# A slot table made on chip and gathered rows instead of scattered slots in a routed-expert layer

### Which function is being tuned?

```python
def _expert(h, g, u, d):
    return jnp.einsum('...i,hi->...h', jax.nn.silu(h @ g.T) * (h @ u.T), d)      # 256 -> 704 -> 256
...
shared_out = _expert(x, sg, su, sd)
logits = x @ wr.T + rb
probs = jax.nn.softmax(logits, axis=-1)
scores, idx = jax.lax.top_k(probs, TOP_K)                                         # 2 of 7
scores = scores / scores.sum(axis=-1, keepdims=True)
w = jnp.sum(scores[..., None] * jax.nn.one_hot(idx, E_ROUTED, dtype=x.dtype), axis=-2)
out = shared_out
for e in range(E_ROUTED):
    out = out + w[..., e:e + 1] * _expert(x, rg[e], ru[e], rd[e])
...
h = h + _L0_attn_ref(_layernorm(h, axis=-1), L0_attn_Mq, L0_attn_Mk, L0_attn_Mv)
h = h + _L0_ffn_ref(_layernorm(h, axis=-1), L0_ffn_sg, ...)
```

### What does the change do?

The scatters, the slot buffer and its fill go. The normed rows are stored to DRAM by token. For each of the 38 columns of choices (2 choices x 19 tiles) a one-hot of the slot's lane (128 wide) and one of its half tile (50 wide), the second also multiplied by the token's id and by three parts of its weight, are made; TensorE multiplies and sums them into a table of 5 fields x 50 half tiles in one PSUM bank. From it VectorE makes the rows to gather, the rows to add to and the weights of every slot. Each slot tile is gathered by two indirect DMAs of GpSimd. 13 shared tiles, not 9, stand beside the front; the keys of nearly all stages are set anew. The last inner block, which has 64 of 128 rows, is done by two products instead of three in the routed tiles and in the shared tiles from the 14th on: the low half of the activations is put in the free 64 partitions, over a second copy of the weights. The routed gates no longer wait for the end of the shared tiles; the first routed down product does.

```diff
-SHARED_BESIDE = 9
+SHARED_BESIDE = 13
...
 def shared_key(t):
-    return 16.0 + 0.95 * t if t < SHARED_BESIDE else 25.0 + 0.45 * (t - SHARED_BESIDE)
+    return 12.525 + 0.8897 * t if t < SHARED_BESIDE else 24.068 + 0.5399 * (t - SHARED_BESIDE)
...
-            sp.dma_start(xg[:, t.slot, 0:SLOT_HALVES],
-                         xslot_d[t.k * ROUTED_TILE:(t.k + 1) * ROUTED_TILE, :].rearrange("(s p) d -> p s d", p=P)
-                         ).then_inc(xg_loaded[t.slot], 16)
+        def store_xn(t):
+            sp.wait_ge(xn_ready, t + 1)
+            sp.dma_start(rows_of(xn_d, t), xn[:, t % 2]).then_inc(xn_stored[t % 2], 16)
...
-        def clear_slots():
...
-            for half in range(SLOT_HALVES):
-                pool.dma_start(xslot_d.rearrange("(n s p) d -> s p n d", p=P, s=SLOT_HALVES)[half],
-                               zero_row[:, half].unsqueeze(1).to_broadcast([P, SLOT_TILES, SLOT_COLS])
-                               ).then_inc(slots_zero, 16)
...
-            pool.indirect_dma_start(xslot_d[:], bass.IndirectOffsetOnAxis(ap=pos[:, choice, t:t + 1], axis=0),
-                                    xn_all[:, t], None).then_inc(scattered, 16)
+        def low_weight_fields(c):
+            pool.wait_ge(hots_made, c + 1)
+            picks = range(CHUNK * c, min(CHUNK * c + CHUNK, PICKS))
+            for field in (3, 4):
+                last = nc.gpsimd.tensor_tensor(
+                    fields[:, c % 2, 0:len(picks), field], fields[:, c % 2, 0:len(picks), 0],
+                    part[:, field - 1, picks[0]:picks[-1] + 1].unsqueeze(2).to_broadcast([P, len(picks), HALF_TILES]),
+                    ALU.mult)
+            last.then_inc(low_fields, 1)
+        def gather(t):
+            if t.step == 0:
+                pool.wait_ge(table_ready, 1)
+                for stored, count in stored_counts(xn_stored, TILES):
+                    pool.wait_ge(stored, count)
+            if t.step >= 2:
+                pool.wait_ge(xT4_made, t.k - 1)
+            for half in range(SLOT_HALVES):
+                at = SLOT_HALVES * t.k + half
+                pool.indirect_dma_start(xg[:, t.slot, half], None, xn_d[:],
+                                        bass.IndirectOffsetOnAxis(ap=gather_at[:, at:at + 1], axis=0)
+                                        ).then_inc(xg_loaded[t.slot], 16)
...
-        pipeline(pool, SLOT_TILES, [(2, add_results), (0, slot_ids)], 0, True)
+        pipeline(pool, SLOT_TILES, [(0, later(gather)), (2, add_results), (0, slot_weights)], 0, True)
...
+                if q < 2:
+                    nc.scalar.activation(hT[:, t.slot, 0, 2 * q:2 * q + 2], blocks_of(prod[:, s], ROUTED_TILE), ACT.Copy
+                                         ).then_inc(hT_hi, 1)
+                else:
+                    nc.scalar.activation(hT[:, t.slot, 0, 4], prod[:, s, 0:ROUTED_TILE], ACT.Copy)
+                    nc.scalar.activation(hT[0:P // 2, t.slot, 0, 5], prod[0:P // 2, s, ROUTED_TILE:], ACT.Copy
+                                         ).then_inc(hT_hi, 1)
...
+        def hots(c):
...
+            picks = slice(CHUNK * c, min(CHUNK * c + CHUNK, PICKS))
+            n = picks.stop - picks.start
+            nc.vector.tensor_tensor(lane_hot[:, c % 2, 0:n], lanes[:].unsqueeze(1).to_broadcast([P, n, P]),
+                                    lane[:, picks].unsqueeze(2).to_broadcast([P, n, P]), ALU.is_equal)
+            next_step(nc.vector.tensor_tensor(
+                fields[:, c % 2, 0:n, 0], half_tiles[:].unsqueeze(1).to_broadcast([P, n, HALF_TILES]),
+                half_tile[:, picks].unsqueeze(2).to_broadcast([P, n, HALF_TILES]), ALU.is_equal))
...
+            nc.vector.tensor_tensor(fields[:, c % 2, 0:n, 2], fields[:, c % 2, 0:n, 0],
+                                    part[:, 1, picks].unsqueeze(2).to_broadcast([P, n, HALF_TILES]), ALU.mult
+                                    ).then_inc(hots_made, 1)
+        def read_table():
+            dve.wait_ge(table_filled, CHUNKS)
...
+        def fill_table(c):
+            pe.wait_ge(hots_made, c + 1)
+            pe.wait_ge(low_fields, c + 1)
...
+            for pick in range(CHUNK * c, min(CHUNK * c + CHUNK, PICKS)):
+                last = nc.tensor.matmul(banks[:, RANKED, TABLE_AT:TABLE_AT + TABLE], lane_hot[:, c % 2, pick - CHUNK * c],
+                                        fields[:, c % 2, pick - CHUNK * c].rearrange("p f n -> p (f n)"),
+                                        start=pick == 0, stop=pick == PICKS - 1, skip_group_check=True)
+            last.then_inc(table_filled, 1)
...
+                if q == 0 and t.step == 0:
+                    pe.wait_ge(sy_ready, TILES)
...
+                        else:
+                            for wp, rows in STACKED:
+                                last = nc.tensor.matmul(banks[:, 5 + half, 0:DIM],
+                                                        hT[0:rows, t.slot, 0, block, P * half:P * half + P],
+                                                        pieces(2, wp, slice(DIM * block, DIM * block + DIM), rows),
+                                                        start=False, stop=wp == 1, skip_group_check=True)
...
         pe.wait_ge(piece_ready, PIECES)
-        pe.wait_ge(pos_ready, 1)
-        pe.wait_ge(sy_ready, TILES)
```

More of the change, by code:

```diff
@@ L52 @@
 SLOT_HALVES = ROUTED_TILE // P
-SLOT_COLS = DIM + 2
-SLOT_ID, SLOT_WEIGHT = DIM, DIM + 1
+HALF_TILES = SLOT_TILES * SLOT_HALVES
+PICKS = TOP * TILES
+CHUNKS = 4
+CHUNK = -(-PICKS // CHUNKS)
+FIELDS = 5
+TABLE = FIELDS * HALF_TILES
+MIDDLE = ROWS // 2
+W_STEP = 4096.0
 NEVER = -3e38
 TAKEN = -1e30
-SHARED_BESIDE = 9
+SHARED_BESIDE = 13
 ROUTER_LAG = 6
@@ L232, in program @@
         ("best", [P, TILES], F32), ("best_code", [P, TILES], F32),
[L233 to L238, removed]
+        ("second", [P, TILES], F32), ("second_code", [P, TILES], F32), ("chosen", [P, 2, TILES], F32),
+        ("weight", [P, TOP, TILES], F32), ("pos", [P, PICKS], I32), ("lane_i", [P, PICKS], I32), ("half_i", [P, PICKS], I32),
+        ("lane", [P, PICKS], F32), ("half_tile", [P, PICKS], F32), ("part", [P, 4, PICKS], F32), ("part16", [P, 2, PICKS], F16),
+        ],
+        res_at)
+    (res, yos), _ = region(res_at, [("res", [P, 2, DIM], F32), ("yos", [P, 2, DIM], F32)])
     mqk32 = w_stage[:].rearrange("p s x -> p (s x)")[:, 0:DIM_BLOCKS * 2 * QK].rearrange("p (b x) -> p b x", b=DIM_BLOCKS)
@@ L368, in store_values, with load_values, stage @@
             sp.dma_start(rows_of(v_d, t), v0[:, t % 2]).then_inc(v_stored[t % 2], 16)
[L370 to L383, removed]
+        def load_values(image):
+            pair, b = image // 2, image % 2
+            def stage(g):
+                if image == 0:
+                    if g == 0:
+                        sp.wait_ge(vbd_zero, 1)
+                    if g >= 2:
+                        sp.wait_ge(o_made, 2 * (g - 1))
+                first = (GROUP_IMAGES * g + image) * TOKENS
+                for stored, count in stored_counts(v_stored, (first + TOKENS - 1) // P + 1):
+                    sp.wait_ge(stored, count)
+                sp.dma_start(vbd[64 * b:64 * b + TOKENS, g % 2, pair, :, b, :],
+                             v_d[first:first + TOKENS, :].rearrange("t (g d) -> (t g) d", d=VAL)
+                             .rearrange("(h k) d -> k h d", k=TOKENS)).then_inc(vbd_loaded[g % 2], 16)
+            return stage
         def store_attention(pair):
@@ L514, in low_hidden @@
             return stage
[L516 to L532, removed]
@@ new lines, in _ @@
+        in_order((TILES, tile_key, [(-0.805, power(aggr1, mv1, sd1, r1, root1, eps1)),
+                                    (0.438, power(aggr2, mv2, sd2, r2, root2, eps2)), (0.795, gain),
+                                    (1.036, power(aggr3, mv3, sd3, r3, root3, eps3)),
+                                    (5.932, add_attention), (6.082, power(aggr4, mv4, sd4, r4, root4, eps4))]),
+                 (GROUPS, group_key, [(0.967, shares)]),
+                 (TILES, shared_key, [(0.361, low_hidden(0)), (0.464, low_hidden(1))]),
+                 once(-0.500, widen_shift), once(2.958, zero_values), once(2.237, zero_slack),
+                 once(2.735, zero_products),
+                 (CHUNKS, lambda c: 26.5 + 0.3 * c, [(-2.412, low_weight_fields)]),
+                 once(26.834, lambda: gather(FIRST_ROUTED)))
@@ L559, in add_results, with slot_weights @@
             for half in range(SLOT_HALVES):
[L560 removed]
+                pool.indirect_dma_start(out[:], bass.IndirectOffsetOnAxis(
+                                            ap=add_at[:, SLOT_HALVES * t.k + half:SLOT_HALVES * t.k + half + 1], axis=0),
                                         yo[:, t.slot, half], None, compute_op=ALU.add).then_inc(added, 16)
[L563 to L564 removed]
+        def slot_weights(t):
+            if t.step == 0:
+                pool.wait_ge(table_ready, 1)
             if t.step >= 2:
[L566 to L571 removed]
+                pool.wait_ge(y_out, t.k - 1)
```

(79 more changed lines are left out.)

221 lines of the change are left out of this document (114 added, 107 removed).

### Where does the old version spend its time?

How to read it: one execution, slowest core, us unless ns; L and a number is a source line. 1 busy time by engine, 2 the same in 40 slices (tenths; PEclk the granted TensorE clock), 3 DMA queues, 4 the chain that set the end, 5 groups by cost and what they waited for, 6 DMA issues and landing times.

```text
span 812.5 us, 19932 instructions
## 1 busy us (share of the span) xinstructions
PE 706.2 (87%) x7398; PEld 608.7 (75%) x7398; DVE 411.9 (51%) x892; ACT 349.6 (43%) x628; POOL 265.7 (33%) x381
## 2 busy tenths in 40 slices
PE   3588978899999999996569965999999999999992
PEld 2367766688878898985457954888888888888882
DVE  5477645455766655465676632444444444344431
ACT  3345333344455653456454420344344344443441
POOL 1334343233343332332318570132233223323322
PEclk9799868878899998897988995999999999999997
DMA  6343379324223221136656722222322232223212
GB/s 191 129 124 119 86 223 201 89 86 133 76 80 96 66 79 61 39 103 217 225 185 209 209 100 84 39 42 41 52 39 46 45 52 39 41 50 49 40 16 26
DMA packets 67221, 77.69 MB, mean 96 GB/s; under 512 B 25732, under 2 KB 58284, under 8 KB 67028
## 3 DMA queue, kind: packets, MB, share of 16 engines
q1 hardware_dynamic: 56340, 58.08, 24.2%
q0 software_dynamic: 10816, 18.71, 12.3%
HBM read 45.88 MB, written 30.89 MB: 94 GB/s over the span
## 4 chain that ended last, share of the span: by engine, by line
PE 64%; POOL 8%; DVE 8%; DMA 7%; SPq 5%; issue 4%; ACT 3%; DVEq 1%; ACTq 0%; POOLq 0%
PE banks L1308 22%; PE banks L1325 12%; POOL xslot_d L538 5%; PE banks L1135 5%; PE banks L1087 5%; PE banks L1153 5%; PE banks L1200 4%; SPq L381 3%; PE banks L1169 3%; DMA w_stage<-in_pieces 2%; PE banks L1243 2%; DMA attn_d<-ob 1%; PE banks L1270 1%; PE banks L1077 1%; DMA xslot_d<-xn_all,pos 1%
## 5 line engine op out<-in xcount | busy, mean ns | idle before, releaser
L1308 PE MATMUL banks<-xh,expert_w 128*128 128x256 f16 x1650 | 194.3, 274 | 4.0 <-issue 4.0
L1308 PEld LDWEIGHTS banks<-xh,expert_w 128*128 x1650 | 160.3, 98 | 28.3 <-issue 9.5
L560 POOL DMA_INDIRECT out<-yo,ids x50 | 77.6, 1552 | 163.6 <-ACT yo L749 156.0
L1325 PE MATMUL banks<-expert_w,hT 128*128 (+1 forms) x900 | 113.2, 272 | 2.1 <-DVE hT L1030 2.1
L1325 PEld LDWEIGHTS banks<-expert_w,hT 128*128 128x128 f16 (+1 forms) x900 | 85.3, 97 | 18.0 <-issue 7.9
L727 ACT ACTIVATE silu<-banks 128x512 f32<-128x512 f32 x75 | 44.8, 597 | 118.2 <-PE banks L1308 118.2
L1200 PE MATMUL banks<-xTs,expert_w 128*128 128x128 f16 x1254 | 86.8, 234 | 8.1 <-DVE yos L934 4.2
L1200 PEld LDWEIGHTS banks<-xTs,expert_w 128*128 128x128 f16 x1254 | 81.3, 106 | 11.9 <-issue 8.6
L1014 DVE SCALAR_TENSOR_TENSOR prod<-banks,silu 128x512 f32<-128x512 f32 x50 | 34.6, 692 | 97.7 <-ACT silu L727 97.7
L1030 DVE TENSOR_TENSOR hT<-prod,hT 128x512 f16<-128x512 f32 x75 | 51.9, 692 | 53.0 <-ACT hT L736 53.0
L1135 PE MATMUL banks<-xnT,mqk 128*128 128x152 f16 x768 | 67.3, 248 | 11.7 <-DVE prob L867 9.3
(11 more groups left out here) (146 smaller groups left out, 936.7 us busy)
## 6 DMA issues: line engine op xcount, KB each, us to landing
w_stage<-in_pieces SPq DMA_DIRECT2D x24, 768.0 KB, 6.0
pix<-in_patches SPq DMA_DIRECT2D x19, 384.0 KB, 3.8
xslot_d<-zero_row POOLq DMA_DIRECT2D x2, 3225.0 KB, 24.3
xg<-xslot_d SPq DMA_DIRECT2D x25, 258.0 KB, 2.7
h_d<-h SPq DMA_DIRECT2D x19, 128.0 KB, 3.1
v_d<-v SPq DMA_DIRECT2D x19, 128.0 KB, 3.0
vbd<-v_d SPq DMA_DIRECT2D x64, 38.0 KB
attn_d<-ob SPq DMA_DIRECT2D x32, 76.0 KB
```

Source lines behind the costliest of these rows:

```text
L560: pool.indirect_dma_start(out[:], bass.IndirectOffsetOnAxis(ap=ids[:, t.slot, half:half + 1], axis=0), yo[:, t.slot, half], None, compute_ ...
L1308: last = nc.tensor.matmul(banks[:, bank, ROUTED_TILE * block:ROUTED_TILE * block + ROUTED_TILE], pieces(d, wp, slice(cols + P * block, col ...
L1325: last = nc.tensor.matmul(banks[:, 5 + half, 0:DIM], hT[0:rows, t.slot, hp, block, P * half:P * half + P], pieces(2, wp, slice(DIM * block ...
```

### How fast was the old version?

| | before |
|---|---|
| median of 3 runs | 812.16 us (811.16 to 814.45) |
| the profiled execution: time / span | 814.51 us / 812.5 us |
| mean granted TensorE clock | 0.914 |
| TensorE busy | 706.2 us (87%), 7,398 matmuls |
| VectorE / ScalarE / GpSimd busy | 411.9 / 349.6 / 265.7 us |
| DMA moved | 77.69 MB, mean 96 GB/s |
| fill of the slot buffer | 2 transfers of 3,225 KB, 24.3 us to landing |

### Faster or slower?

New time over old: 0.9633, so faster.

| | before | after |
|---|---|---|
| median | 811.64 us (5 runs, 810.27 to 814.45) | 780.33 us (5 runs, 779.26 to 786.46) |
| ratio after / before | | 0.9633, 95% interval 0.9606 to 0.9659 |
| profiled execution: time / span | 814.51 / 812.5 us | 786.46 / 784.6 us |
| TensorE busy | 706.2 us | 698.2 us |
| router's choice begins (VectorE's first operation of the ranking) | 415.0 us | 406.4 us |

A forecast was written before the change was run, and what follows sets the result against it. The prediction took the stretch between front and routed experts as bound by the scatters, and the routed stage by TensorE. It summed 812 - 20 (earlier routed start) - 6 (stacked half block) = 786 us, range 772 to 801.

The forecast's parts named there:

- Where the kernel was bound: Between front and routed experts: TensorE nearly empty from 481 to 501 us, waiting on 38 GpSimd scatters, 43.4 us.
- The front would end 12 us late: Front: four added shared tiles cost TensorE some 22 us, gaps absorb part; routing begins about 12 us late, near 427.
- VectorE's path to the table is the longer one, 49 us: After the front: VectorE's routing arithmetic, one-hots, fields, small operations and interleaved work outlast TensorE's path, 427 + 49 is 476 us.
- Five more microseconds from the table to the first routed product: After VectorE's path ends at 476 us: gather, transposes and splitting, so routed tiles begin at about 481 instead of 501.
- The two products saved in each slot tile give 6 us: Routed stage, TensorE-limited: stacking takes 2 of 36 down products from each of 25 tiles, 50 x 126 ns is 6 us.

### Why the total was right and three of its terms were not

The measured time, 780.3 us, lies 5.7 us below the forecast of 786, in the range. That it lies so near is luck: three misses cancel. Counted in the profiled executions (814.5 and 786.5 us), the choice came 20.6 us earlier than forecast, the stretch from there to the first routed product took 12.7 us more than forecast, and 6 us forecast for the routed stage did not come. The terms came out like this.

- **Where the kernel was bound: right, but not alone.** The forecast took the nearly empty TensorE between 481 and 501 us for a wait on the 38 scatters. (The 43.4 us that it gave for them are GpSimd's busy time; from the first issue at 426.1 us to the last landing at 488.8 us the scatters took 62.7 us.) In the new order the kernel with scatters took 79.9 us from the choice to the first routed product, the changed one 66.7. In the old order, with ten shared tiles behind the choice, the table did not shorten this stretch: 93.1 us against 86.1.
- **The front would end 12 us late: wrong, and the largest miss.** The forecast set four moved shared tiles (22 us of TensorE) against the front's gaps and named the fill of the slot buffer without giving it a time. The choice came at 406.4 us, 8.6 us earlier than before (415.0), although TensorE did 23.9 us more work up to 406 us (363.2 against 339.3). With the 6.45 MB fill alone put back the kernel took 804.6 us instead of 780.3, and the choice came at 424.2 us. The DMA engines are then full from 110 to 140 us (shares of 1.03, 1.05 and 0.99), and a store of 128 KB that took 3.6 us without the fill took 21.9, 18.7 of them for SyncE's issue alone. TensorE then works 16.2 instead of 27.7 us in the 30 us from 120 on. The Trainium skill, page DMA: Bandwidth & Descriptors, section Issuing engines are not separate DMA queues, says that DMAs issued by different engines "will ultimately run on the same 16 DMA engines and interleave with each other"; the landings agree: the fill is issued by GpSimd, and SyncE's transfers are those that slow down.
- **VectorE's path to the table is the longer one, 49 us: right.** From the choice (406.4 us) to the table's last field (454.0 us) it took 47.6 us. Its parts fit too: one-hots and fields took 13.7 us (12 forecast), the piece conversions and the shared tiles' products between them 21.5 us (20 forecast).
- **Five more microseconds from the table to the first routed product, for gather, transposes and splitting: wrong.** It took 19.0. The gather alone took 7.7 us. The last weight piece, whose load waits for one of two stage buffers, was converted only at 469.9 us, and the first rows' splitting stands behind it. Without that load 15.1 us were left of the 19.0.
- **The two products saved in each slot tile give 6 us: wrong, they give nothing that shows.** A slot tile takes 11.77 us, 11.78 before. With three products over 64 rows put back in place of the two stacked ones the kernel took 782.0 us, within the spread of the changed kernel (779.3 to 786.5), and the routed stage 310.9 us against 311.6. TensorE loses about 0.1 us at every change between products over 128 rows and over 64 rows (four products with four changes took 0.85 us, four with none 0.43); the stacked form has four changes in a tile, the old form two, and two products of 0.109 us were paid for two more changes. With both products over all 128 rows, which leaves no change, the routed stage took 301.3 us instead of 311.6. The Trainium skill, page TensorEngine Tiling (Array Packing), section Key Properties, states that changing the tiling mode drains TensorE; the trace agrees, with a gap of 0.21 us in the weight loads ahead of the first load over 64 rows. The weight loads there, in the kernel after:

```profile
512.84 0.10 PEld L1432 LDWEIGHTS banks<-expert_w,hT 128*128 128x128 f16 x1
513.15 0.52 PEld L1432 LDWEIGHTS banks<-expert_w,hT 64*128 64x128 f16 x3 [0.21 <-issue]
```

**The main cause of the 31.3 us** is that the 6.45 MB fill of the slot buffer is gone, in an order that fills the room this leaves. With the fill alone put back the kernel took 24.3 us more (804.6 against 780.3 us). That leaves 7 us for all that table, gathers, moved tiles and new order bring together while the fill stays (804.6 against 811.9 us before, in the same set of runs). But no part carries the gain alone, and the amounts overlap. With only the old order put back (nine shared tiles beside the front, ten behind it), and neither scatters nor fill, the kernel took 806.8 us, 26.5 more than the changed one: the ten tiles and the one-hots on VectorE filled the stretch that the scatters had left, 93.1 us from choice to first routed product against 86.1 before. With the new order over scatters and fill it took 835.5 us, 30.9 more than with table and fill in that order: the denser front ran into the fill and stood still for 29 us, and the scatters still held the first routed product. Only with new order and table together did that stretch fall to 66.7 us (65.8 with the fill put back).

How much of the 835.5 us is owed to the four loads of values standing as one stage in that kernel, and not four, was not separated. What the fill costs in the old order wasn't measured by itself; without fill and scatters the choice came at 404.3 us there, against 415.0 before. Why the choice moves by up to 8 us between executions of nearly the same kernel stays open.

### What carries over to other kernels?

Price a bulk transfer by what lands late beside it, not by its own place off the path: look at the DMA share and at issue-to-landing times of the small transfers in the same window, above all when the stage around it is to be made denser. When a long serial piece is taken out of a stretch in which the main engine is idle, list everything else that ends there (here the other engine's share of the work and the last weight load) before the whole stretch is booked as gain. When single terms miss by more than the total does, the total was luck; check the terms in the trace. Count changes of row count in a stream of matmuls, not only the matmuls: here, computing 64 superfluous rows was cheaper than leaving them out.

### What did the hardware show that was not expected?

- Transfers waited at their issue, not only on their way: beside the fill SyncE stood 18.7 us at the issue of one store of 128 KB, where SyncE's longest issue in the kernel after, from 110 to 160 us, took 4.5 us.
- A change between 128-row and 64-row products costs about 0.1 us on TensorE: 34 down products with four changes take as long as 36 with two (11.77 and 11.78 us a tile), 34 with none take 0.42 us less (11.35).
- VectorE's operations with two inputs in SBUF took longer when they began while GpSimd multiplied the weight fields: a piece conversion of 1.75 us took 2.58, and a 64x128 subtraction of 0.29 us took 1.02. A conversion that began 0.16 us ahead of GpSimd's pair, at 433.28 us, took its usual 1.75; there GpSimd's pair took 3.50 us. Operations with an input in PSUM kept their time (0.69 us at 435.06 us). The timeline of the kernel after:

```profile
433.28 1.75 DVE L956 SCALAR_TENSOR_TENSOR expert_w<-w_stage,expert_w 128x1536 f16<-128x1536 f32 x1
433.44 3.50 POOL L522 TENSOR_TENSOR fields<-fields,part 128x500 f16<-128x500 f16 x2 [3.39 <-DVE fields L1052]
...
436.07 1.02 DVE L941 TENSOR_TENSOR hTs<-prod_b,hTs 64x128 f16<-64x128 f32 x1
...
440.58 3.90 POOL L522 TENSOR_TENSOR fields<-fields,part 128x500 f16<-128x500 f16 x2 [3.64 <-DVE fields L1052]
...
441.02 2.58 DVE L956 SCALAR_TENSOR_TENSOR expert_w<-w_stage,expert_w 128x1536 f16<-128x1536 f32 x1
```

  The pairs of GpSimd products took 2.39 to 3.90 us at 500 elements each and 1.72 us at 400. What this costs the kernel was not tried.
